# First attention of a two-layer decoder on eight cores: scores of two heads in the two row halves of the array, null values folded with the output weights, next queries and keys turned early

## Chip, cores and metric

One Trainium2 chip (trn2), one program on all 8 of its cores, two cores to each of 4 batches. The metric is the device time in microseconds of the slowest core, the median of the runs.

## The reference, cut to what matters

Two decoder layers on x (4 x 512 tokens x 128): layer 0 has an attention of 16 heads of 64 with two null keys and values per head, a cross attention over 77 context tokens, and 160 experts of width 64; layer 1 has an attention of 16 heads of 8, a cross attention and 8 experts of width 256. The change is in the attention of layer 0:

```python
xn = (x - mu) * rsqrt(var + LN_EPS) * gamma
q, k, v = heads(xn @ w_q), heads(xn @ w_kv, first half), heads(xn @ w_kv, second half)
k = concatenate([null_k, k]); v = concatenate([null_v, v])      # 2 null keys per head
q = l2norm(q) * q_scale; k = l2norm(k) * k_scale
sim = einsum('bhid,bhjd->bhij', q, k) * 8 - |j - (i + 2)| * slope[h]
sim = where(j > i + 2, -max, sim)
out = softmax(sim) @ v
x = x + concat_heads(out) @ w_out
```

## The kernel before

`stage_attention_0` (line 387) computes this for all 512 tokens of a batch on each core. Each engine runs its own instruction list; they meet only through semaphores. Products of fp32 matrices are split: a high part in fp32r and the remainder, three products (lines 278 to 280). Products of plain fp32 operands (values, null values) are issued as two passes each.

**Ahead of the loop.** The weights are split (ScalarE high, GpSimd low, line 529); TensorE projects the four token tiles; ScalarE squares, copies keys and values (lines 623 to 636); VectorE copies queries, sums squares, inverts the norms and scales queries and keys of pairs 0 and 1 to unit length (`unit`, line 490). GpSimd clears eight half-empty query tiles (line 575), makes the distance table `dist` (576, 579), and then the constants of later stages.

**The pair of heads.** 128 columns of q or k are a pair g of heads. They are transposed (line 888) into a bank of a ring of three PSUM banks, and ScalarE and VectorE make the high and the low half (queries 652 and 780, keys 657 and 786). For queries, each head has a tile of its own, in which the other head's 64 rows are zero, so that a product over 128 rows gives one head's scores.

**The head.** The loops over h have scoring two heads ahead (`AHEAD`), probabilities in three buffers (`RP`).
- TensorE `score(h, n)`, n = 0, 1, 2: causal row tiles i = 0 to 3 with 130, 258, 386 and 514 keys; a bank holds 512, so tile 3 is cut into 2 and 512 columns. Five chunks, three products each.
- VectorE `score` (796): scores plus bias, negated, with the row minimum, to `sc`. GpSimd makes the bias of each head from `dist` and its slope and copies the null keys in (`head_constants`, 535 to 539).
- ScalarE `exp` (666) with the row sums, VectorE `invert` (807), GpSimd `normalize` (546).
- TensorE `transpose_probs` (925): ten 128 x 128 transposes in three groups through the same ring; copied out by ScalarE (674) and VectorE (814).
- TensorE `values` (939), once a pair: the two heads write the lower and the upper 64 partitions of a bank. `gather_nulls` (559), `pair_nulls` (948), `null_rows` (680) and `pair_end` (955) add, for each pair, the null keys' probabilities times the null values.
- `output_high` (684), `output_low` (801) split the pair's output; six pairs are projected in iteration 15 and two at the end (`project`).

`uses` (470) writes the ring's order out by hand, and `ring_bank` waits for the use three places earlier to be taken out. SP issues the loads in program order and waits at the null values until GpSimd has cleared their tile (570), ahead of the small loads of later stages (520).

## Time and profile before

| | us |
|---|---|
| median of 3 runs (lowest, highest) | 465.94 (464.93, 466.90) |
| the profiled execution | 467.87 |
| span of its slowest core, core 7 | 466.6 |
| spans of the 8 cores | 458.3 to 466.6 |
| busy on core 7: TensorE, VectorE, ScalarE, GpSimd | 379.5, 305.4, 283.2, 259.2 |

Times in the rows are us from the start of core 7's span, durations of one instruction partly in ns. A matmul's row overlaps the next one's; what a group of them costs is read from start to start. The granted clock is given as a share of 2.4 GHz.

### The profile page before, as it was taken

Reading aid. Unit: us, or ns where it says so; the run is one execution under the profiler, and the core shown is the slowest. Engines: PE = TensorE matmul, PEld = TensorE weight load, DVE = VectorE, ACT = ScalarE, POOL = GpSimd, SP = SyncE. Lnnn points to the kernel's source line nnn. Section 1 sums busy time; section 2 is a strip of 40 time slices with the busy share of each in tenths; the row PEclk is TensorE's granted clock in tenths of the full one; section 3 lists DMA queues with packets and bytes.
Section 4 is the critical chain, followed back from the end, with each engine's and each line's share of the span. In section 5 each row is a group of like instructions: output and inputs, shape, how many; then the busy total and the mean of one; then the engine's idle time right before and its main releaser. Section 6 shows DMA issues by size and latency. Waiting matters only on the chain.

```text
span 466.6 us, 6541 instructions; the slowest of 8 cores (458.3 to 466.6 us)
## 1 busy us (share of the span) xinstructions
PE 379.5 (81%) x2124; PEld 273.6 (59%) x2124; DVE 305.4 (65%) x680; ACT 283.2 (61%) x558; POOL 259.2 (56%) x311
## 2 busy tenths in 40 slices
PE   0396998999999957769899999999747676777796
PEld 0274885667666634657567777776424444545686
DVE  6668755677765246756566555557937788365696
ACT  3376746766666213448978888887513787455463
POOL 3698655555544123234587777777951434295064
PEclk9998568999999988859999999999985899989799
DMA  7132000000000000034333322211016000000000
GB/s 178 46 47 44 2 0 1 0 2 1 1 3 0 1 0 0 4 88 113 91 90 91 91 86 75 77 36 43 24 38 232 0 3 0 1 2 1 1 1 11
DMA packets 28518, 17.85 MB, mean 38 GB/s; under 512 B 3580, under 2 KB 27588, under 8 KB 28484
## 3 DMA queue, kind: packets, MB, share of 16 engines
q1 hardware_dynamic: 28484, 17.43, 13.7%
q8 instruction: 17, 0.28, 0.3%
q14 instruction: 17, 0.14, 0.1%
HBM read 17.29 MB, written 0.13 MB: 37 GB/s over the span
## 4 chain that ended last, share of the span: by engine, by line
PE 53%; DVE 17%; POOL 13%; ACT 8%; issue 7%; DMA 1%; POOLq 0%; DVEq 0%; ACTq 0%
PE ps L278 11%; PE ps L279 10%; PE ps L280 10%; PE ps L939 5%; DVE ln_out L345 4%; POOL f_hl L1407 3%; PE ps L925 3%; POOL f_wl L1402 3%; POOL a_prob L1670 2%; POOL f_wl L217 2%; PE ps L955 2%; DVE f_val L2082 2%; PE ps L1843 1%; ACT a_prob L666 1%; POOL ln_rstd L352 1%
## 5 line engine op out<-in xcount | busy, mean ns | idle before, releaser
L1402 POOL TENSOR_TENSOR f_wl<-f_raw,f_wh 128x1024 fp32r<-128x1024 f32 (+1 forms) x25 | 53.4, 2136 | 17.3 <-ACT f_wh L1491 17.3
L1407 POOL TENSOR_TENSOR f_hl<-f_hid,f_hh 128x1024 fp32r<-128x1024 f32 x20 | 49.1, 2455 | 21.6 <-ACT f_hh L1498 21.5
L546 POOL TENSOR_SCALAR a_prob<-a_prob,a_rsum 128x130 f32<-128x130 f32 (+1 forms) x64 | 33.8, 546 | 45.3 <-DVE a_rsum L807 45.3
L1523 ACT ACTIVATE f_act_h<-ps 128x512 f32<-128x512 f32 x80 | 47.2, 607 | 18.9 <-PE ps L280 18.6
L666 ACT ACTIVATE a_prob<-a_sc,a_nmax 128x130 f32<-128x130 f32 (+1 forms) x64 | 35.9, 561 | 33.1 <-DVE a_nmax L796 32.7
L1538 DVE TENSOR_TENSOR f_hid<-f_act_h,ps 128x1024 f32<-128x1024 f32 x40 | 47.0, 1216 | 11.2 <-PE ps L1436 11.2
L1542 DVE TENSOR_TENSOR f_hl<-f_hid,f_hh 128x1024 fp32r<-128x1024 f32 x20 | 29.5, 1474 | 32.6 <-ACT f_hh L1498 32.6
L278 PE MATMUL ps<-f_xh,f_wh 128*128 128x512 f32 (+1 forms) x112 | 44.4, 396 | 2.9 <-POOL f_wl L1402 2.6
L1498 ACT ACTIVATE f_hh<-f_hid 128x1024 fp32r<-128x1024 f32 x40 | 42.7, 1066 | 5.5 <-DVE f_hid L1538 5.2
L796 DVE CUSTOM_DVE_ANT_0 a_sc<-ps,a_bias 128x130 f32<-128x130 f32 (+1 forms) x64 | 30.2, 491 | 22.6 <-PE ps L280 17.2
L279 PE MATMUL ps<-f_xh,f_wl 128*128 128x512 f32 (+1 forms) x112 | 41.9, 374 | 0.0
L280 PE MATMUL ps<-f_xl,f_wh 128*128 128x512 f32 (+1 forms) x112 | 41.6, 372 | 0.0
L278 PE MATMUL ps<-f_hh,f_wh 128*128 128x512 f32 x80 | 34.2, 428 | 4.3 <-POOL f_wl L1402 2.2
L358 PE MATMUL ps<-ident,ln_out 128*128 128x128 f32 x20 | 6.3, 403 | 37.0 <-DVE ln_out L345 37.0
L1670 POOL TENSOR_SCALAR a_prob<-a_prob,a_rsum 128x256 f32<-128x256 f32 (+1 forms) x32 | 18.3, 586 | 30.5 <-DVE a_rsum L1718 30.5
L352 POOL TENSOR_TENSOR ln_rstd<-ln_var_eps,mhalf 128x4 f32<-128x4 f32 (+1 forms) x7 | 6.5, 930 | 46.8 <-DVE ln_var_eps L320 29.9
L280 PE MATMUL ps<-f_hl,f_wh 128*128 128x512 f32 x80 | 31.6, 395 | 0.0
L279 PE MATMUL ps<-f_hh,f_wl 128*128 128x512 f32 x80 | 31.4, 392 | 0.0
L278 PE MATMUL ps<-a_kh,a_qh 128*128 128x130 f32 (+4 forms) x80 | 30.1, 376 | 1.2 <-POOL a_kl L539 1.2
L278 PEld LDWEIGHTS ps<-f_xh,f_wh 128*128 128x128 f32 x112 | 22.4, 200 | 11.5 <-POOL f_wl L1402 5.8
L925 PE MATMUL ps<-ident,a_prob 128*128 128x128 f32 x160 | 27.5, 290 | 0.8 <-ACT a_pt L674 0.8
L279 PE MATMUL ps<-a_kh,a_ql 128*128 128x130 f32 (+4 forms) x80 | 27.2, 340 | 0.0
(345 smaller groups left out, 1042.3 us busy)
## 6 DMA issues: line engine op xcount, KB each, us to landing
f_raw<-in_expert_gates SPq DMA_DIRECT2D x20, 256.0 KB, 3.0
f_raw<-in_expert_downs SPq DMA_DIRECT2D x20, 256.0 KB, 3.4
f_dense<-in_dense_pairs SPq DMA_DIRECT2D x4, 768.0 KB, 9.1
a_qn<-in_L_attn_w_q SPq DMA_DIRECT2D x1, 512.0 KB, 5.2
a_kn<-in_L_attn_w_kv SPq DMA_DIRECT2D x1, 512.0 KB, 8.2
a_vv<-in_L_attn_w_kv SPq DMA_DIRECT2D x1, 512.0 KB, 9.1
a_vv<-in_L_attn_w_out SPq DMA_DIRECT2D x1, 512.0 KB, 5.4
x_resid<-in_x SPq DMA_DIRECT2D x1, 256.0 KB, 3.6
```

The source lines that it names most:

```text
L278: pe.matmul(out, lh, rh, start=start, stop=False, skip_group_check=skip)
L279: pe.matmul(out, ll, rh, start=False, stop=False, skip_group_check=skip)
L280: return pe.matmul(out, lh, rl, start=False, stop=stop, skip_group_check=skip)
L546: last = pool.tensor_scalar(prob[:, h % RP, i, 0:keys(i)], prob[:, h % RP, i, 0:keys(i)], rsum[:, h % RP, i:i + 1], 0.0, ALU.mult, ALU.add)
L666: act.activation(prob[:, r, i, 0:keys(i)], sc[i][:], ACT.Exp, scale=-1.0, bias=nmax[:, r, i:i + 1], accum_out=sums[:, r, i:i + 1]).then_in ...
L796: v.tensor_tensor_reduce(sc[i][:], slot(i), bias[h % 2][:, S - P - i * P:NK], -1.0, 3.0e38, ALU.add, ALU.min, nmax[:, h % RP, i:i + 1]).th ...
L925: last = pe.transpose(ps[:, bank, at:at + P], prob[:, h % RP, i, NULLS + kt * P:NULLS + (kt + 1) * P], k.ident[:])
L1402: pool.tensor_tensor(wl[n % WR][:, cols, :], raw[n % WR][:, cols, :], wh[n % WR][:, cols, :].bitcast(F32), ALU.subtract).then_inc(s["low_o ...
L1407: pool.tensor_tensor(hl[u % (R // 2)][:], hid[u % (R // 2)][:], hh[u % (R // 2)][:].bitcast(F32), ALU.subtract).then_inc(s["hl_odd"], 1)
L1498: act.activation(hh[u % (R // 2)][:], hid[u % (R // 2)][:], ACT.Copy).then_inc(s["hh_done"], 1)
L1523: act.activation(act_h[w % RA // 2][:, w % 2, :], k.bank(HB[w % len(HB)]), ACT.Silu).then_inc(s["act_done"], 1)
L1538: v.tensor_tensor(hid[u % (R // 2)][:], act_h[u % (RA // 2)][:], ps[:, first:first + 2, :], ALU.mult).then_inc(s["hid_done"], 1)
```

## The change

- Scores are made for a pair at once: query tiles hold both heads, each matmul takes 64 rows, alternating between the lower and the upper half, each half writing two banks of its own. Tile 3 is cut into 126 and 388 columns. The slope is taken out of the bias: keys (and null keys) are divided by it, VectorE adds `dist` itself and multiplies by minus the slope, writing into the probabilities' buffers, of which there are four; the exponential works in place.
- Null values: 32 rows of null probabilities (16 heads x 2) are gathered over the whole loop; null values, laid out with zeros, are multiplied once with the output weights (16 matmuls) ahead of the loop, and one matmul adds the result ahead of the last projection.
- An iteration is a pair; scoring is one pair ahead; the transposes of the next-but-one pair's queries and keys come after the first values and after the first probability groups. GpSimd scales queries as well as keys from pair 2 on; reciprocals come for two row tiles of both heads. One bank holds the pair's output, where there were two.
- The clearing of query tiles, the biases and the two late loads of null values go; two loads come ahead of the output weights'.

Core of the diff, indented eight columns less (removed functions stand above; removed lines are mostly left out here):

```diff
-    AHEAD = 2
-    RP = 3
+    RP = 4
...
+kscale_of = sb("kscale_of", [P, PAIRS])
...
-nv = sb("nv", [4, PAIRS, P])
+nv_raw = sb("nv_raw", [H0 * NULLS, 2, HD0])
+nv_pad = sb("nv_pad", [P, PAIRS * (H0 * NULLS + 2 * NULLS)])
+nv_out = sb("nv_out", [H0 * NULLS, D])
...
-qh, ql = ([[sb(f"{n}{r}{e}", [P, S], F32R) for e in range(2)] for r in range(2)] for n in ("qh", "ql"))
+qh, ql = ([sb(f"{n}{r}", [P, S], F32R) for r in range(2)] for n in ("qh", "ql"))
...
-RING, OB, YB, TOK = (3, 4, 5), (6, 7), 0, (1, 2)
-SLOT = (0, keys(0), 512, 2 * 512 - NULLS)
...
+RING, OB, YB, TOK = (4, 5, 6), 7, 0, (1, 2)
+SLOT = (512, 512 + keys(0), 0, keys(2))
+FIRST_PART = 512 - keys(2)
+def slot(i, e, lo=0, hi=None):
+    at = 2 * 512 * e + SLOT[i]
+    return flat_ps[:, at + lo:at + (keys(i) if hi is None else hi)]
...
+for g in range(PAIRS):
+    later = g + 2 < PAIRS
+    uses += [("q", g + 2)] * later + [("a", 2 * g), ("b", 2 * g)] + [("k", g + 2)] * later + [("c", 2 * g)]
+    uses += [("a", 2 * g + 1), ("b", 2 * g + 1), ("c", 2 * g + 1)]
+uses.append(("n", 0))
...
+            for two, null in enumerate((nk_raw, nv_raw)):
+                sp.dma_start(null[:, half, :],
+                             d["L0_attn_null_kv"].rearrange("h (n two) d -> two (h n) d", two=2)[two]).then_inc(s["loaded"], 16)
...
-        sp.wait_ge(s["nulls"], 1)
-        nvp = d["L0_attn_null_kv"].rearrange("(g e) (n two) d -> e two n g d", two=2, e=2)
-        for e in range(2):
-            sp.dma_start(nv[2 * e:2 * e + 2, :, e * HD0:(e + 1) * HD0], nvp[e, 1]).then_inc(s["nv_in"], 16)
-        sp.wait_ge(s["nv_in"], 16 * 2)
...
+        def null_keys(g):
+            if g >= 2:
+                pool.wait_ge(s["tile_scored"], TILES * (g - 1))
+            pool.tensor_copy(kh[g % 2][:, 0:NULLS], nkh[:, g, :].bitcast(F32))
+            pool.tensor_copy(kl[g % 2][:, 0:NULLS], nkl[:, g, :].bitcast(F32)).then_inc(s["null_keys"], 1)
...
+        def normalize_pair(g):
+            pool.wait_ge(s["rs_ready"], 2 * g + 1)
+            normalize(2 * g, (0, 1))
+            normalize(2 * g + 1, (0, 1))
+            pool.wait_ge(s["rs_ready"], 2 * g + 2)
+            for h in (2 * g, 2 * g + 1):
+                normalize(h, (2, 3)).then_inc(s["normalized"], 1)
+                gather_nulls(h)
+        def unit_pair(g):
+            unit(pool, 0, g).then_inc(s["q_unit"], 1)
             unit(pool, 1, g).then_inc(s["k_unit"], 1)
...
+        unit_pair(2)
+        normalize_pair(0)
+        for g in range(PAIRS - 1):
+            if g + 3 < PAIRS:
+                unit_pair(g + 3)
+            if g + 2 < PAIRS:
+                null_keys(g + 2)
+            normalize_pair(g + 1)
...
+        act.wait_ge(s["nv_zero"], 1)
+        act.wait_ge(s["nk_done"], 1)
         for half in range(2):
...
+            last = act.activation(own_columns(half), by_pair(half, 1), ACT.Copy)
+        last.then_inc(s["nv_pad_done"], 1)
...
+        act.wait_ge(s["nv_folded"], 1)
+        act.activation(nv_out[:], ps[0:H0 * NULLS, OB, 0:D], ACT.Copy).then_inc(s["nv_out_ready"], 1)
...
-            for e in range(2):
-                rows = slice(e * HD0, (e + 1) * HD0)
-                last = act.activation(qh[g % 2][e][rows, :], ps[rows, ring("q", g), :], ACT.Copy)
-            last.then_inc(s["qhi_ready"], 1)
+            act.activation(qh[g % 2][:], k.bank(ring("q", g)), ACT.Copy).then_inc(s["qhi_ready"], 1)
...
-            act.activation(prob[:, r, i, 0:keys(i)], sc[i][:], ACT.Exp, scale=-1.0,
...
+        def exp(g, i, e):
+            r = (2 * g + e) % RP
+            act.wait_ge(s["tile_scored"], g * TILES + 2 * i + e + 1)
+            act.activation(prob[:, r, i, 0:keys(i)], prob[:, r, i, 0:keys(i)], ACT.Exp, scale=-1.0,
                            bias=nmax[:, r, i:i + 1], accum_out=sums[:, r, i:i + 1]).then_inc(s["exp_done"], 1)
...
-            act.wait_ge(s["pair_done"], g + 1)
-            act.activation(oh[g], k.bank(OB[g % 2]), ACT.Copy).then_inc(s["oh_ready"], 1)
+            act.wait_ge(s["pv_c"], g + 1)
+            act.activation(oh[g], k.bank(OB), ACT.Copy).then_inc(s["oh_ready"], 1)
...
+        for g in range(PAIRS):
+            scored = g + 1 < PAIRS
+            if scored:
+                exp(g + 1, 0, 0)
+                exp(g + 1, 0, 1)
+            if g + 2 < PAIRS:
+                prepare_q(g + 2)
+            if scored:
+                exp(g + 1, 1, 0)
+                exp(g + 1, 1, 1)
+            evacuate(2 * g)
+            if scored:
+                exp(g + 1, 2, 0)
+            if g + 2 < PAIRS:
+                prepare_k(g + 2)
+            if scored:
+                exp(g + 1, 2, 1)
+            if g:
+                output_high(g - 1)
+            evacuate(2 * g + 1)
+            if scored:
+                exp(g + 1, 3, 0)
+                exp(g + 1, 3, 1)
+        act.wait_ge(s["nptr"], 1)
+        act.activation(pn[:], ps[0:H0 * NULLS, ring("n", 0), :], ACT.Copy).then_inc(s["npt_evac"], 1)
...
+        for h, slope in enumerate(slopes):
+            v.memset(kscale_of[h % 2 * HD0:(h % 2 + 1) * HD0, h // 2:h // 2 + 1], 1.0 / slope)
...
+        step(v.tensor_scalar(kscale_of[:], kscale_of[:], kscale[:, 0:1], None, ALU.mult))
...
+            last = v.tensor_tensor(nk_s[rows, :, :], by_pair(half, 0),
+                                   kscale_of[rows, :].unsqueeze(2).to_broadcast([HD0, PAIRS, NULLS]), ALU.mult)
+        step(last)
+        step(v.tensor_copy(nkh[:], nk_s[:]))
+        v.tensor_tensor(nkl[:], nk_s[:], nkh[:].bitcast(F32), ALU.subtract).then_inc(s["nk_done"], 1)
...
-            for e in range(2):
-                rows = slice(e * HD0, (e + 1) * HD0)
-                last = v.tensor_tensor(ql[r][e][rows, :], ps[rows, ring("q", g), :], qh[r][e][rows, :].bitcast(F32), ALU.subtract)
-            last.then_inc(s["qst_ready"], 1)
+            v.tensor_tensor(ql[g % 2][:], k.bank(ring("q", g)), qh[g % 2][:].bitcast(F32), ALU.subtract).then_inc(s["qst_ready"], 1)
...
+        def score(g, i):
+            v.wait_ge(s["score"], 3 * g + max(i, 1))
+            for e in range(2):
+                h = 2 * g + e
+                if i == 0 and h >= RP:
+                    v.wait_ge(s["ptr_c"], h - RP + 1)
+                    v.wait_ge(s["ptok_ready"], h - RP + 1)
+                v.tensor_tensor_reduce(prob[:, h % RP, i, 0:keys(i)], slot(i, e), dist[:, S - P - i * P:NK], -slopes[h], 3.0e38,
+                                       ALU.add, ALU.min, nmax[:, h % RP, i:i + 1]).then_inc(s["tile_scored"], 1)
...
+        def invert(g, half):
+            v.wait_ge(s["exp_done"], g * TILES + (half + 1) * TILES // 2)
+            if half == 0 and g >= 2:
+                v.wait_ge(s["normalized"], 2 * (g - 1))
+            rows, at = slice(2 * g % RP, 2 * g % RP + 2), slice(2 * half, 2 * half + 2)
+            v.reciprocal(rsum[:, rows, at], sums[:, rows, at]).then_inc(s["rs_ready"], 1)
...
+        for g in range(PAIRS):
+            scored = g + 1 < PAIRS
+            if scored:
+                score(g + 1, 0)
+            if g:
+                invert(g, 1)
+            if scored:
+                score(g + 1, 1)
+            if g + 2 < PAIRS:
+                prepare_q(g + 2)
+            if scored:
+                score(g + 1, 2)
+            evacuate(2 * g, 1)
+            if g + 2 < PAIRS:
+                prepare_k(g + 2)
+            evacuate(2 * g, 2)
+            if scored:
+                invert(g + 1, 0)
+                score(g + 1, 3)
+            if g:
+                output_low(g - 1)
+            evacuate(2 * g + 1, 1)
+            evacuate(2 * g + 1, 2)
         output_low(PAIRS - 1)
...
+        pe.wait_ge(s["w_low"], 4)
+        for g in range(PAIRS):
+            for half in range(2):
+                last = pe.matmul(ps[0:H0 * NULLS, OB, 0:D], nv_pad[:, g * H0 * NULLS:(g + 1) * H0 * NULLS],
+                                 wo[half][:, g, :].bitcast(F32), start=(g + half == 0), stop=(g == PAIRS - 1 and half == 1))
+        last.then_inc(s["nv_folded"], 1)
...
+        def score(g, n):
...
+                pe.wait_ge(s["null_keys"], g + 1)
+                if g:
+                    pe.wait_ge(s["tile_scored"], TILES * g)
+            if n == 2:
+                pe.wait_ge(s["tile_scored"], TILES * g + 4)
+            for i, lo, hi in (((0, 0, keys(0)), (1, 0, keys(1))), ((2, 0, keys(2)), (3, 0, FIRST_PART)), ((3, FIRST_PART, NK),))[n]:
                 tile = slice(i * P, (i + 1) * P)
-                last = split_product(pe, slot(i, lo, hi), (qh[r][e][:, tile], ql[r][e][:, tile]),
-                                     (kh[r][:, lo:hi], kl[r][:, lo:hi]))
+                for part, (left, right) in enumerate(((qh, kh), (ql, kh), (qh, kl))):
+                    for e in range(2):
+                        rows = slice(e * HD0, (e + 1) * HD0)
+                        last = pe.matmul(slot(i, e, lo, hi), left[r][rows, tile], right[r][rows, lo:hi],
+                                         start=(part == 0), stop=(part == 2))
             last.then_inc(s["score"], 1)
...
+            if n == 0:
+                if g:
+                    pe.wait_ge(s["o_ready"], g)
+                else:
+                    pe.wait_ge(s["nv_out_ready"], 1)
...
+        def null_rows():
+            pe.wait_ge(s["ptok_ready"], H0)
+            bank = ring_bank("n", 0)
             for i in range(NT):
-                last = pe.transpose(ps[0:4, bank, i * P:(i + 1) * P], ptok[g % 2][:, i, :], k.ident[:])
+                last = pe.transpose(ps[0:H0 * NULLS, bank, i * P:(i + 1) * P], ptok[:, i, :, :].rearrange("p h n -> p (h n)"), k.ident[:])
             last.then_inc(s["nptr"], 1)
-        def pair_end(g):
-            pe.wait_ge(s["npt_evac"], g + 1)
-            if g == 0:
-                pe.wait_ge(s["nv_in"], 16 * 2)
-            pe.matmul(k.bank(OB[g % 2]), nv[:, g, :], pn[:], start=False, stop=True,
-                      skip_group_check=True).then_inc(s["pair_done"], 1)
...
+        for g in range(PAIRS + 1):
+            scored, turned = g + 1 < PAIRS, g < PAIRS
+            if scored:
+                score(g + 1, 0)
+            if g:
+                values(g - 1, 0)
+            if g + 2 < PAIRS:
+                prepare_q(g + 2)
+            if scored:
+                score(g + 1, 1)
+            if turned:
+                transpose_probs(2 * g, 0)
+                transpose_probs(2 * g, 1)
+            if g + 2 < PAIRS:
+                prepare_k(g + 2)
+            if g:
+                values(g - 1, 1)
+            if turned:
+                transpose_probs(2 * g, 2)
+            if scored:
+                score(g + 1, 2)
+            if g:
+                values(g - 1, 2)
+            if turned:
+                transpose_probs(2 * g + 1, 0)
+                transpose_probs(2 * g + 1, 1)
+                transpose_probs(2 * g + 1, 2)
+            if g == PAIRS - 1:
+                null_rows()
+                pe.wait_ge(s["tile_scored"], TILES * PAIRS)
+                for done in range(PAIRS - 2):
+                    project(done)
         project(PAIRS - 2)
+        pe.wait_ge(s["npt_evac"], 1)
+        pe.matmul(k.bank(YB), nv_out[:], pn[:], start=False, stop=False, skip_group_check=True)
```

## Rows read from the trace of the kernel before

**Rows 1.** Busy time in three windows of one pair of heads each: us, engines (instructions), clock.
```profile
108.50:121.20 12.70, 12.30 (x81) 8.63 (x81) 9.23 (x28) 8.57 (x24) 7.17 (x15) 1.00 0.01 1
...
sum 38.20, PE 37.06 PEld 26.04 DVE 27.41 ACT 25.84 POOL 20.34; mean PE 12.35 PEld 8.68 DVE 9.14 ACT 8.61 POOL 6.78
```

**Rows 2.** Longest wait in the same three pairs: us in total, times, longest.
```profile
POOL a_prob L546 <- DVE a_rsum L807: 15.6, 6, 2.8
```

**Rows 3.** Timeline of TensorE over one pair: start, us, group, [idle before].
```profile
99.99 0.60 PE L948 MATMUL ps<-ident,a_ptok 128*4 128x128 f32 x4 [0.37 <-DVE a_kl L786]
100.34 0.31 PE L278 MATMUL ps<-a_kh,a_qh 128*128 128x130 f32 x1
...
101.22 1.08 PE L939 MATMUL ps<-a_pt,a_vv 128*64 128x512 f32 x4
102.23 0.66 PE L925 MATMUL ps<-ident,a_prob 128*128 128x128 f32 x4
...
103.08 0.42 PE L278 MATMUL ps<-a_kh,a_qh 128*128 128x386 f32 x1
...
103.72 0.25 PE L279 MATMUL ps<-a_kh,a_ql 128*128 128x2 f32 x1
...
104.01 0.87 PE L939 MATMUL ps<-a_pt,a_vv 128*64 128x384 f32 x4
104.80 0.55 PE L925 MATMUL ps<-ident,a_prob 128*128 128x128 f32 x3
105.11 0.48 PE L278 MATMUL ps<-a_kh,a_qh 128*128 128x512 f32 x1
...
105.97 0.87 PE L939 MATMUL ps<-a_pt,a_vv 128*64 128x256 f32 x8
106.77 0.55 PE L925 MATMUL ps<-ident,a_prob 128*128 128x128 f32 x3
107.25 1.12 PE L955 MATMUL ps<-a_pn,a_nv 4*128 4x512 f32 x2
108.30 0.33 PE L278 MATMUL ps<-a_kh,a_qh 128*128 128x130 f32 x1
```

**Rows 4.** Timeline of TensorE ahead of the loop, at its start and its end.
```profile
45.63 0.84 PE L888 MATMUL ps<-ident,a_qn 128*128 128x128 f32 x4 [4.42 <-DVE a_qn L490]
...
50.62 0.46 PE L278 MATMUL ps<-a_kh,a_qh 128*128 128x130 f32 x1
...
54.94 0.31 PE L278 MATMUL ps<-a_kh,a_qh 128*128 128x130 f32 x1
...
60.47 0.45 PE L278 MATMUL ps<-a_kh,a_qh 128*128 128x130 f32 x1 [1.16 <-POOL a_kl L539]
...
61.90 1.06 PE L925 MATMUL ps<-ident,a_prob 128*128 128x128 f32 x4
...
150.36 1.08 PE L939 MATMUL ps<-a_pt,a_vv 128*64 128x512 f32 x4
...
167.05 0.40 PE L280 MATMUL ps<-a_out,a_wo_h 128*128 128x512 f32 x1
```

**Rows 5.** Timeline of VectorE ahead of the loop: the low halves of the first queries.
```profile
48.36 1.38 DVE L780 TENSOR_TENSOR a_ql<-ps,a_qh 64x512 fp32r<-64x512 f32 x2
```

**Rows 6.** Windows of two and of five us, columns as in rows 1.
```profile
46.00:48.00 2.00, 1.70 (x8) 0.90 (x7) 2.00 (x3) 1.32 (x3) 1.80 (x3) 0.50 0.00 0
72.00:74.00 2.00, 1.09 (x8) 0.97 (x8) 1.96 (x5) 0.70 (x4) 0.95 (x4) 0.80 0.00 0
370.00:375.00 5.00, 3.17 (x20) 2.08 (x18) 4.14 (x14) 4.14 (x12) 2.29 (x4) 1.00 0.00 0
```

**Rows 7.** Groups by line and form, same three pairs: busy us, mean ns of one.
```profile
L490 DVE TENSOR_TENSOR a_qn<-a_qn,a_sq 128x512 f32<-128x512 f32 x3 | 2.0, 681 | 0.0
L535 POOL TENSOR_SCALAR a_bias<-a_dist 128x514 f32<-128x514 f32 x6 | 3.8, 626 | 0.3
L490 POOL TENSOR_TENSOR a_kn<-a_kn,a_sq 128x512 f32<-128x512 f32 x2 | 2.1, 1048 | 0.2
```

More of the change, by code:

```diff
@@ L542, in normalize @@
-                def normalize(h):
-                    pool.wait_ge(s["rs_ready"], h + 1)
-                    for i in range(NT):
+                def null_keys(g):
[3 more added lines that the diff above has]
+                    pool.tensor_copy(kl[g % 2][:, 0:NULLS], nkl[:, g, :].bitcast(F32)).then_inc(s["null_keys"], 1)
+                def normalize(h, tiles):
+                    for i in tiles:
@@ L799, in output_low @@
                 def output_low(g):
                     v.wait_ge(s["oh_ready"], g + 1)
[L801 to L807 removed]
+                    v.tensor_tensor(ol[g], k.bank(OB), oh[g].bitcast(F32), ALU.subtract).then_inc(s["o_ready"], 1)
```

242 lines of the change are left out of this document (59 added, 183 removed).

## Prediction

> **What bounds the kernel now.** I read the windows first, then the waits, then TensorE's timeline over one pair of heads and around the loop's ends, and last the groups by line. All parts that the diff touches lie in the first attention, which ends at 167.5 us of the 466.6 us span; what follows starts from its output, so it moves as a block. The heads go in pairs, three pairs in 38.2 us (the windows are cut where ScalarE starts to copy a pair's output), and TensorE is busy for 12.35 us of 12.73 at a granted clock of 1.00, the upper level of 2.4 GHz; VectorE has 9.14, ScalarE 8.61, GpSimd 6.78 us of work in a pair [rows 1]. GpSimd waits 15.6 us in three pairs for the reciprocal sums that start a normalization [rows 2]: it is not late, it is fed late. So TensorE is the bound of this loop, and what a pair costs is read off its timeline, start to start [rows 3]:
> - scores of one head: 100.34 to 101.22, 103.08 to 104.01 and 105.11 to 105.97, thus 0.88 + 0.93 + 0.86 = 2.67 us; two heads 5.34;
> - values of the pair: 101.22 to 102.23, 104.01 to 104.80, 105.97 to 106.77, thus 2.60 us;
> - the null keys' probabilities: four small transposes with a wait of 0.37 us ahead of them, 0.72 us in all up to 100.34, and the product with the null values, 107.25 to 108.30, 1.05 us;
> - the rest, 12.73 - 5.34 - 2.60 - 1.77 = 3.0 us: 20 transposes of probabilities and 8 of queries and keys.
>
> The loop over seven pairs of scoring runs from 60.47 to 150.36 us, 89.9 us or 12.84 a pair [rows 4].
>
> **The change, part by part.**
>
> *Null values.* The 0.72 and the 1.05 us go from every pair. In their place: one group of four transposes and one product at the end (1.4 us, by the same rows), and a fold of null values with output weights ahead of the loop: 16 products of 128 columns in two passes each. Two passes of 512 columns took 1.05 us [rows 3], so 32 of 128 take an estimated 4.2 us. They go where TensorE now idles for 4.42 us before 45.63 [rows 4], from about 42.5 us, when the last values have been copied out, to 46.7. The first query transposes come 1.1 us later, but their products' first reader on VectorE starts only at 48.36 [rows 5], after four unit scalings, so I cost it at nothing. If the clock were at its lower level there (0.50 in 46 to 48 us, [rows 6]) the fold would take 1.43/0.88 = 1.6 times as long (ratio of the same first score group at 60.47 to 61.90 and at 100.34 to 101.22, [rows 3, 4]), end at 49.3, and cost up to 2.5 us. The other way, a TensorE that does not idle may keep the upper level; bounds +2.5 and -1.
>
> *Scores of two heads in two row halves.* Instruction count: 5 chunks x 3 parts x 2 heads = 30 as before, but with 64 rows each, alternating halves. The 2-column chunk becomes 126 columns, tile 3 thus 126 + 388; the columns stay 3 x 1288 per head. What two halves cost together, no row shows. The nearest is the values group, where two heads write different column halves: four passes of 512 columns in 1.01 us, against two passes of 512 in 1.05 us for the null product, which uses one part of the array [rows 3]. So two column halves run side by side. From the values groups (1.01 us for 2 x 512 columns per half, 0.79 for 2 x 384) a pass costs 0.86 ns per column and each visit to that form about 0.13 us on top. At half of that per column (these are one-pass products) 3864 columns take 1.7 us a pair: the lower bound. Upper bound with side-by-side streams but weight loads one after another: the 2-column products follow each other in (104.01 - 103.72)/2 = 0.145 us, x 30 = 4.35 us. I take 2.7, nearer to the lower, because the values visits show no serial loads. The Trainium skill, "TensorE: Matmul & The Clock Gate", Part 3 (The mechanism), says that products in different row groups start a few ns apart and that only loads for another row group overlap a running product; by it the scores would be at the lower bound, and the trace agrees as far as column halves go, for rows no run here shows it yet.
>
> The three score groups become visits of a form of their own between transposes (full array) and values (column halves): 3 x 0.13 = 0.4 us a pair more. The Trainium skill, "TensorEngine Tiling (Array Packing)", Tiling Modes (Key Properties), speaks against the change here: each change of tiling mode drains the engine. The 0.13 us on top of a values visit is what the trace shows of it; left out, the sum would be 0.4 us a pair lower.
>
> TensorE per pair: 12.73 - 1.77 - 5.34 + 2.7 + 0.4 = 8.7 us.
>
> *The other engines* [rows 1, 5, 7]. VectorE: one query split of 0.69 us in place of two, and the query scaling (0.68) goes to GpSimd: 9.14 - 1.37 = 7.8 us. The score reduction is the same work from the same banks; it now writes where the exponentials lie. GpSimd: no more bias, 2 x 0.63 us, but a second scaling of 1.05: 7.17 - 1.25 + 1.05 = 7.0. ScalarE: one query split and the null rows fewer, about 7.5.
>
> *Order.* Scoring reaches only one pair ahead and score banks are single, so the four engines now hand work on inside one period. I followed one iteration by these durations: VectorE waits for the first score group (0.8 us, in part covered by its last copies), for ScalarE's halves of queries and of keys (0.5 us each); the reciprocals of the last two tiles come only after the next pair's first score tiles, and the normalized first head is due just when TensorE has done the second score group. That makes 7.8 + 1.5 = 9.3 us on VectorE, beyond TensorE's 8.7. A period of 9.3 us is what I take; ends for this case 8.3 (waits covered) and 10.3 (each wait a half longer, scores at 4.35). Gain: 7 x (12.84 - 9.3) = 24.8 us.
>
> *Prologue.* The queries' low halves at 48.36 take one instruction of 0.69 us, not two [rows 5], so the scores start at about 49.8 instead of 50.62. Now one head's scores at the low clock take 50.62 to 54.94, 4.32 us, two heads' reach 59.3, and the third head waits until 60.47 for GpSimd's null keys [rows 4]. After, one pass of 4.3 us for both heads (side by side at half the clock; VectorE's reading of the first tiles lies inside it) plus VectorE's last two tiles (2 x 0.62) puts the loop's start at 55.3: gain 5 us (ends 1 and 6). The waits added to ScalarE before its squares (for the null copies) delay it by about 1 us, which its waits for TensorE in the projection take up; 8 clearings of query halves, 3.9 us of GpSimd, lie ahead of constants nobody waits for, so nothing. Sixteen tiny VectorE fills lie in its wait for the input. SP issues two more small loads and, no longer waiting for a cleared tile, the other stages' loads some 10 us earlier; these are read after 167 us, nothing.
>
> *End.* From 150.36 to 167.5 us now 17.1 us. After, the six early projections, values, split, last projections stay, two null products fewer and one null product more, which lies beside the last split; first head's normalization is later. Gain 0.5 us.
>
> **Sum:** 24.8 + 5 + 0.5 = 30.3 us off the profiled execution's 467.9, 437.6; it ran 1.9 us over the median of the runs, so **436 us** against 465.9.
>
> **Rivals.**
> 1. *Row halves do not run side by side*, or the change does not do what it says. Scores then cost 5.34 less the 2-column products (about 0.6), 4.7 us, TensorE 10.7 and the period about 11.1; prologue 1.2. Gain 12.2 + 1.2 + 0.5 = 14: 452 us. For it: no row shows row halves at once. Against: column halves do.
> 2. *The handing-on binds harder*, GpSimd or VectorE late in each iteration, period 10.8: 14.3 + 5 + 0.5 = 20: 446 us. For: no slack from pair to pair. Against: no engine but TensorE is over 7.8 us.
> 3. *Slower: the clock.* In the loop TensorE would idle some 0.6 us in 9, and waits pushed the clock down before: 0.80 in 72 to 74 us, around 0.9 us of idle [rows 6]. If the whole loop ran at 1.2 GHz, a pair would take 8.7 x 1.63 = 14.2 us on TensorE, 7 x 1.4 = +9.5, less 5.5 elsewhere but about 2 more at the end: 472 us. It decides from a period of 12.84 + 5.5/7 = 13.6 us, with the low level for nine tenths of the loop. Against: at 370 to 375 us TensorE was busy for 3.17 us of 5 at 1.00 [rows 6].
>
> **Chances.** Forecast 0.73, rival 1 0.14, rival 2 0.09, rival 3 0.04 (of it 0.03 truly slower, the rest near no change). The range: 8.3 us a period with 6 in the prologue gives 467.9 - 38.3 - 1.9 = 428; at the other side 10.3 gives 443, and it reaches to rival 2 and into rival 1: 428 to 449. A measurement of this kernel tells about 0.5% (2.3 us) from no change; faster by more than that 0.94, within it 0.03, slower 0.03.
>
> **What would show it.** Right: TensorE's score matmuls with 64 rows, starting in twos some ns apart, a pair of heads every 9 to 9.7 us, TensorE no longer at 97% and VectorE over 80% busy in the loop, no 4x512 product in the loop, the loop's start near 55 us. Rival 1: score starts one after another, TensorE still over 95% busy. Rival 2: side by side, yet TensorE idle over 2 us a pair before the first probability transposes, released by GpSimd. Rival 3: granted clock 0.5 in the loop. Fold: query transposes at 46.7 us, and if after 48.5, the 2.5 us are paid. The forecast is wrong if the period is above 10.3 us or the time outside 428 to 449.

## The result, and the profile after

The changed kernel takes **444.25 us** (median of 4 runs, 443.86 to 444.70) against 466.42 us for the kernel before on the same chip (4 runs, 464.93 to 467.48): a ratio of 0.9533, interval 0.9508 to 0.9557. It is 22.2 us faster where 30 were forecast. 444.25 lies in the range of 428 to 449, 8 us above the 436 named. Ratios here and below compare the runs in which no die was granted a clearly lower clock; on the chip that ran e9 to e12 a part of the cores was granted 0.88 or so in nearly every run, those of the kernel before too (median 478.4 us), so these four have no ratio and are read from the other cores.

The profiled execution took 444.7 us, core 2 spanning 443.5. Section 1 of its page has busy time, share of the span and instructions of each engine; the clock line comes from its section 2, in tenths for 40 slices:

```profile
PE 353.1 (80%) x2115; PEld 253.0 (57%) x2115; DVE 294.0 (66%) x685; ACT 274.0 (62%) x544; POOL 250.7 (57%) x293
...
PEclk9998969999989798599999999999956999989699
```

TensorE has 26 us less to do, VectorE 11. A window of one pair, columns as in [rows 1], here from one pair's first scores to the next pair's:

```profile
96.93:106.76 9.83, 9.00 (x74) 6.05 (x75) 7.41 (x26) 7.53 (x23) 6.82 (x15) 1.00 0.01 2
```

A pair now takes 9.83 us, TensorE is busy for 9.00 of them and waits for 0.83, at a clock of 1.00. TensorE's timeline of that pair, to be held against [rows 3]:

```profile
96.93 0.33 PE L939 MATMUL ps<-a_kh,a_qh 64*128 64x130 f32 x2 [0.82 <-DVE a_nmax L797]
97.07 0.30 PE L939 MATMUL ps<-a_kh,a_ql 64*128 64x130 f32 x2
97.18 0.30 PE L939 MATMUL ps<-a_kl,a_qh 64*128 64x130 f32 x2
...
97.82 1.08 PE L966 MATMUL ps<-a_pt,a_vv 128*64 128x512 f32 x4
98.83 0.66 PE L903 MATMUL ps<-ident,a_qn 128*128 128x128 f32 x4
99.41 0.44 PE L939 MATMUL ps<-a_kh,a_qh 64*128 64x386 f32 x2
...
100.43 0.98 PE L949 MATMUL ps<-ident,a_prob 128*128 128x128 f32 x7
101.25 0.60 PE L903 MATMUL ps<-ident,a_kn 128*128 128x128 f32 x4
101.78 0.87 PE L966 MATMUL ps<-a_pt,a_vv 128*64 128x384 f32 x4
102.58 0.55 PE L949 MATMUL ps<-ident,a_prob 128*128 128x128 f32 x3
103.05 0.45 PE L939 MATMUL ps<-a_kh,a_qh 64*128 64x388 f32 x2
...
103.78 0.87 PE L966 MATMUL ps<-a_pt,a_vv 128*64 128x256 f32 x8
104.58 1.35 PE L949 MATMUL ps<-ident,a_prob 128*128 128x128 f32 x10
106.76 0.33 PE L939 MATMUL ps<-a_kh,a_qh 64*128 64x130 f32 x2 [0.83 <-DVE a_nmax L797]
```

Read start to start: the three score groups take 0.89 + 1.02 + 0.73 = 2.64 us for both heads. Two products of 130 columns take 0.11 us together (97.07 to 97.18), which is what one product took in the kernel before (100.48 to 100.60 on its core 7). In the single records of the trace the two products of such a twosome start 3 to 6 ns apart for 126, 386 and 388 columns, and 24 to 35 ns apart in most of those with 130 and 258. Values take 2.61, as they did. The rest, 9.00 - 2.64 - 2.61 = 3.75 us, is 28 transposes.

What were these before? [Rows 3] show the scores of one head, 2.67 us, and the prediction doubles them. But TensorE's timeline of the kernel before (core 7) has the other head of the same pair a little ahead, between transposes alone:

```profile
95.57 0.33 PE L278 MATMUL ps<-a_kh,a_qh 128*128 128x130 f32 x1
...
96.37 0.60 PE L925 MATMUL ps<-ident,a_prob 128*128 128x128 f32 x4
...
97.17 0.43 PE L278 MATMUL ps<-a_kh,a_qh 128*128 128x386 f32 x1
...
98.04 0.55 PE L925 MATMUL ps<-ident,a_prob 128*128 128x128 f32 x3
98.34 0.47 PE L278 MATMUL ps<-a_kh,a_qh 128*128 128x512 f32 x1
...
99.12 0.49 PE L925 MATMUL ps<-ident,a_prob 128*128 128x128 f32 x3
```

Its scores took 0.80 + 0.87 + 0.78 = 2.45 us. So two heads took 5.12 us and not 5.34, and the 28 transposes 12.73 - 5.12 - 2.60 - 1.77 = 3.24 us and not 3.0.

The idle 0.82 has VectorE's row minima (L797) behind it. VectorE's timeline ahead of it:

```profile
92.94 0.56 DVE L816 COPY a_pt<-ps 128x384 f32<-128x384 f32 x1 [0.96 <-PE ps L966]
93.41 0.74 DVE L786 SCALAR_TENSOR_TENSOR a_kl<-ps,a_kscale_of,a_kh 128x512 fp32r<-128x512 f32 x1
94.94 0.56 DVE L816 COPY a_pt<-ps 128x384 f32<-128x384 f32 x1 [0.79 <-PE ps L966]
95.42 0.17 DVE L809 RECIPROCAL a_rsum<-a_sums 128x4 f32<-128x4 f32 x1
95.50 0.66 DVE L797 CUSTOM_DVE_ANT_0 a_prob<-ps,a_dist 128x514 f32<-128x514 f32 x1
...
96.09 0.69 DVE L797 CUSTOM_DVE_ANT_0 a_prob<-ps,a_dist 128x514 f32<-128x514 f32 x1
```

The copy of probability group c (94.94) waits 0.79 us for TensorE's values (L966). It writes over `pt`, which the previous pair's third values read; they start at 103.78 in the pair above, so at 93.95 one period earlier. Behind the copy stand tile 3's two reductions, 95.50 to 96.9; and TensorE's next first scores wait for all eight reductions of the pair before. The waits from 57.2 to 126.4 us (total, times, longest) have it in every pair: TensorE's longest, 2.95 us, lies ahead of the loop's first scores, and the other six are 0.82 or 0.83 each.

```profile
DVE a_pt L816 <- PE ps L966: 11.3, 12, 1.4
PE ps L939 <- DVE a_nmax L797: 7.9, 7, 3.0
```

**The time from row to row**, both profiled executions. The first scores start at 50.73 (before: 50.62), the loop at 57.22 (60.47), its last values at 126.40 (150.36), and the last output projection ends about 144.5 (167.45). So of 23.0 us, 3.3 came ahead of the loop and 20.7 from seven pairs (69.2 us against 89.9), and 1.0 was lost at the end (18.1 against 17.1). What follows took 299.0 us, as before. These are the slowest cores. Core 7 spent 89.9 us in the seven pairs before, the others 87.6 to 88.7, since its clock was low for longer (0.80 at 72 to 74 us, [rows 6]); by the medians of the cores, first scores to loop, loop and end took 9.3, 87.8 and 17.8 us before (without core 7) and 6.5, 69.0 and 18.0 after, the end counted up to the transposes that follow the projection.

### The profile page after: what moved, and what is told of

It reads as the page before. It is cut to its first block, busy times and chain, and to the rows that moved or that the text cites. A ratio compares the mean times of both kernels' runs of the same rounds, so it can differ in the third digit from the quotient of the medians.

```text
span 443.5 us, 6401 instructions; the slowest of 8 cores (436.1 to 443.5 us)
## 1 busy us (share of the span) xinstructions
PE 353.1 (80%) x2115; PEld 253.0 (57%) x2115; DVE 294.0 (66%) x685; ACT 274.0 (62%) x544; POOL 250.7 (57%) x293
## 4 chain that ended last, share of the span: by engine, by line
PE 52%; DVE 18%; POOL 13%; issue 8%; ACT 6%; DMA 1%; POOLq 0%; DVEq 0%; ACTq 0%
PE ps L278 10%; PE ps L280 9%; PE ps L279 9%; PE ps L966 4%; PE ps L939 4%; DVE ln_out L345 4%; POOL f_hl L1441 3%; PE ps L949 3%; POOL f_wl L1436 3%; POOL a_prob L1704 2%; POOL f_wl L217 2%; PE ps L903 2%; DVE f_val L2116 2%; PE ps L1877 1%; POOL ln_rstd L352 1%
## 5 line engine op out<-in xcount | busy, mean ns | idle before, releaser
L662 ACT ACTIVATE a_prob<-a_prob,a_nmax 128x130 f32<-128x130 f32 (+3 forms) x64 | 35.4, 555 | 7.9 <-DVE a_nmax L797 7.9
L797 DVE CUSTOM_DVE_ANT_0 a_prob<-ps,a_dist 128x130 f32<-128x130 f32 (+3 forms) x64 | 28.2, 483 | 1.7 <-PE ps L939 1.7
L816 DVE COPY a_pt<-ps 128x384 f32<-128x384 f32 x32 | 17.0, 553 | 17.5 <-PE ps L966 16.9
L949 PE MATMUL ps<-ident,a_prob 128*128 128x128 f32 x160 | 24.8, 296 | 1.5 <-POOL a_prob L547 1.5
L358 PEld LDWEIGHTS ps<-ident,ln_out 128*128 128x128 f32 x20 | 3.2, 172 | 38.9 <-DVE ln_out L345 38.1
```

Of the source, the lines that this page charges most:

```text
L662: act.activation(prob[:, r, i, 0:keys(i)], prob[:, r, i, 0:keys(i)], ACT.Exp, scale=-1.0, bias=nmax[:, r, i:i + 1], accum_out=sums[:, r, i ...
L949: last = pe.transpose(ps[:, bank, at:at + P], prob[:, h % RP, i, NULLS + kt * P:NULLS + (kt + 1) * P], k.ident[:])
```

## The experiments

Whole times spread here, since each core's projection and later layers run at the clock granted just then. So beside the ratios I read, on each core of a profiled run, the start of the first scores, of the loop (the second pair's first scores), of the last pair's first scores and of the transposes that follow the output projection. Medians over the cores granted 0.925 or more on average, us:

| kernel | first scores to loop | first iteration | period after it | last first scores to output | all |
|---|---|---|---|---|---|
| before | - | - | - | - | 114.9 |
| changed | 6.49 | 10.01 | 9.83 | 27.8 | 93.5 |
| e1 tile 3 before copy | 6.54 | 10.43 | 9.33 | 26.1 | 89.7 |
| e2 heads in turn | 6.55 | 10.05 | 9.85 | 29.2 | 95.0 |
| e3 values together | 6.54 | 10.03 | 9.94 | 24.2 | 90.5 |
| e4 prologue reductions | 5.04 | 10.14 | 9.83 | 28.6 | 93.2 |
| e5 GpSimd after first units | 6.48 | 10.15 | 9.83 | 27.1 | 93.2 |
| e6 turned late | 6.49 | 10.81 | 11.73 | 28.3 | 104.3 |
| e7 before, no null values | - | - | - | - | 107.0 |
| e8 fold left out | 6.54 | 10.03 | 9.83 | 28.5 | 94.3 |
| e9 three orders | 5.05 | 9.77 | 9.33 | 26.1 | 88.3 |
| e10 all values together | 5.05 | 9.27 | 10.33 | 24.6 | 90.6 |
| e11 whole rows | 7.13 | 9.49 | 11.37 | 28.5 | 102.4 |
| e12 last values together | 5.04 | 9.48 | 9.33 | 24.6 | 85.8 |

### The missed ring: e1

```diff
                     if g + 2 < PAIRS:
                         prepare_k(g + 2)
-                    evacuate(2 * g, 2)
                     if scored:
                         invert(g + 1, 0)
                         score(g + 1, 3)
+                    evacuate(2 * g, 2)
```

> One edit to the changed kernel: VectorE reduces tile 3 of the next pair before it copies out the third group of the even head, not after. My theory: the period of 9.83 us is a ring: the last values of the previous pair end, only then may that copy write (0.79 us of wait), tile 3 stands behind it, and TensorE's next scores wait 0.83 us for tile 3. The wait then goes: period 9.0 to 9.1 us, seven pairs, 5 to 5.5 us off 444.3, so 439. Rival: TensorE's work sets the period and the wait only moves to the transposes of the odd head (their bank is freed later): under 1.5 us, 443 or more.

Measured: ratio 0.9442 (0.9382 to 0.9502) to the kernel before, and a period of 9.33 us. TensorE no longer waits at the first scores. Two rows of TensorE's timeline, core 3:

```profile
92.78 0.55 PE L949 MATMUL ps<-ident,a_prob 128*128 128x128 f32 x3 [0.23 <-DVE a_pt L816]
93.25 0.33 PE L939 MATMUL ps<-a_kh,a_qh 64*128 64x130 f32 x2
```

The wait of 0.82 is gone and one of 0.23 for the late copy has come in; busy time is now 9.11 in 9.33. So the period did not come down to the 9.0 or 9.1 us that I expected, and the gain is 4.2 us by the ratios (3.8 by the table), not 5 to 5.5. The ring itself is shown: 0.5 us in each of five periods. The end adds 1.7 by the medians, of which 1.0 is the ring's: it took 27.1 us on four cores of the changed kernel, granted 1.00 from 120 to 136 us, 28.5 or 28.6 on the other four, granted 0.89 there, and in e1 26.1 on all eight. The first iteration took 0.4 longer.

### The halves side by side: e11, e2

```diff
-                                rows = slice(e * HD0, (e + 1) * HD0)
+                                rows = slice(0, P)
```

In e11 each product spans both heads' 64 rows, so each head's scores are the sum of both heads'. The columns and the number of products stay.

> Every score product of the changed kernel over all 128 rows instead of 64, so that two products can't run at once (each head's scores become the sum of both heads'; the number of products and columns stays). The scores of a pair took 2.64 us with the halves side by side; one after the other they should take twice that, about 5.3 us as in the kernel before, so the period grows from 9.83 by up to 2.6 us to 12.4, and the time from 444.5 to about 461 us (444.5 + 7 x 2.4 - ...; at the start another 2 us). The rival, that the products didn't overlap and the gain came from the fewer folded columns, has them stay at 2.6 us and the time at 444.5 us.

Measured, core 2, first TensorE's timeline, then a window of one pair:

```profile
97.80 0.39 PE L939 MATMUL ps<-a_kh,a_ql 128*128 128x130 f32 x2
98.03 0.39 PE L939 MATMUL ps<-a_kl,a_qh 128*128 128x130 f32 x2
```

```profile
86.19:97.56 11.37, 10.54 (x75) 8.00 (x75) 7.60 (x26) 7.53 (x23) 6.83 (x15) 1.00 0.00 0
```

Two products of 130 columns now take 0.23 us, not 0.11. TensorE has 10.54 us of work in a pair, not 9.00, and the period is 11.37: concurrency is worth **1.54 us a pair** and 8.9 us in all by the medians (102.4 - 93.5), 8.0 between the fastest cores (100.5 and 92.5). I expected up to 2.6 a pair. The score groups take 1.56 + 1.75 + 1.25 = 4.56 us (86.19 to 87.75, 89.17 to 90.92, 93.33 to 94.58), 1.92 more than side by side, and the transposes cost less, 10.54 - 4.56 - 2.61 = 3.37 us and not 3.75: scores over whole rows have the transposes' form of the array. The other 5.12 - 4.56 = 0.56 us of the saving in scores doesn't come from concurrency; the products of 2 columns are what went, but no run takes them alone.

Does it matter that the products of two heads alternate?

```diff
-                        for part, (left, right) in enumerate(((qh, kh), (ql, kh), (qh, kl))):
-                            for e in range(2):
+                        for e in range(2):
+                            for part, (left, right) in enumerate(((qh, kh), (ql, kh), (qh, kl))):
```

> One edit to the changed kernel: each chunk's three score products are issued for the lower half, then for the upper half, instead of in turn. The products, their halves and columns stay. Theory: two row halves run together only when they are issued in turn, so a pair's scores go from 2.64 us to about twice that, less one overlap per chunk: 4.4 to 5 us; as the scores lie on the ring, 7 x 2 = 12 to 16 us more, 456 to 460. Rival: what the change saved on scores is the two-column product and the shorter order, not the halves side by side: under 3 us more.

Measured: ratio 0.9503 (0.9471 to 0.9536), period 9.85. In TensorE's timeline the matmuls start in the same twos, although three of one head are issued ahead of three of the other:

```profile
94.89 0.31 PE L939 MATMUL ps<-a_kh,a_ql 64*128 64x130 f32 x2
95.00 0.31 PE L939 MATMUL ps<-a_kl,a_qh 64*128 64x130 f32 x2
```

My expectation failed: three products deep, the order in which the kernel issues them makes no difference to the starts. What puts them in this order the trace doesn't say.

### What the parts bring: e7, e6

e7 is the kernel **before** with the null values' part left out (null transposes, their copies, the null product); null keys stay.

```diff
-            if h % 2:
-                uses.append(("n", h // 2))
...
-                    if h % 2:
-                        null_rows(h // 2)
-                    elif h:
+                    if h % 2 == 0 and h:
...
-                    if h % 2:
-                        pair_nulls(h // 2)
-                    elif h:
-                        pair_end(h // 2 - 1)
```

> The kernel before with the null values' part left out (transposes of null probabilities, their copy and the product with the null values; the null keys stay in scores and softmax, the null values are missing in the output). It prices what folding once can save. Theory: TensorE is the bound, so all of 1.77 us a pair goes: period 12.73 to 10.96, 8 x 1.77 = 14 us off 466.4, 452. Rival: the products' time is hidden behind another ring, under 7 us.

Measured: ratio 0.9816 (0.9774 to 0.9858), 8.6 us, where I expected 14, and a period of 12.03 instead of 12.73, which makes 4.9 us in seven pairs. By the medians of the cores the loop from its third head's scores to its last values fell from 87.8 to 82.2 us and the stretch behind it from 17.8 to 14.9. TensorE's work fell to 10.7 us in a pair, but a wait took the larger part back. From its timeline:

```profile
97.28 0.30 PE L278 MATMUL ps<-a_kh,a_qh 128*128 128x130 f32 x1 [1.27 <-POOL a_kl L537]
```

GpSimd's copies of the null keys stand behind its normalization and become the next bound, 0.7 us below the old one. Alone, this part of the change brings 0.7 of its 1.77 us a pair.

e6 is the changed kernel with the queries and keys of the next-but-one pair turned behind the transposes of the even head's probabilities, and their splits on the other engines moved likewise (the ring's order with them):

```diff
-            uses += [("q", g + 2)] * later + [("a", 2 * g), ("b", 2 * g)] + [("k", g + 2)] * later + [("c", 2 * g)]
+            uses += [("a", 2 * g), ("b", 2 * g), ("c", 2 * g)] + [("q", g + 2), ("k", g + 2)] * later
```

> The changed kernel with the queries and keys of the next-but-one pair turned late in an iteration on all engines (after the third score group, keys after the last values), their ring places too. Theory: TensorE's next scores then wait for the keys' low half, which comes after tile 3 on VectorE: 0.5 to 1 us a pair, six pairs, 3 to 6 us more, 447 to 450. Rival: they were early enough for it not to matter, or the two waits of VectorE for ScalarE's halves go and it gains: 441 to 444.5.

Measured: ratio 0.9756 (0.9730 to 0.9783), a period of 11.73. Its waits from 57.96 to 127.6 us:

```profile
DVE a_pt L815 <- PE ps L964: 14.5, 10, 2.0
...
PE ps L947 <- DVE a_kl L785: 8.4, 6, 1.4
```

The odd head's third transposes need the ring bank that the keys' low halves are read from. Against this one late order, turning early is worth 10.8 us (104.3 - 93.5), more than the side-by-side scores, and than the 3 to 6 us I had put on it.

### The start: e4, e5, e8

```diff
                 for i in range(NT):
                     score(0, i)
-                    if i % 2:
-                        invert(0, i // 2)
+                invert(0, 0)
+                invert(0, 1)
```

> One edit to the changed kernel: for the first pair VectorE reduces all four tiles of both heads before any reciprocal. Theory: it stood 1.32 us waiting for ScalarE's exponentials, so the loop starts at about 55.8 us instead of 57.2, TensorE's clock falls less, and the first transposes come 1.5 to 3 us earlier: 441.5 to 443. Rival: the exponentials set it, as ScalarE is busy from 52.8 to 58.1 without a long gap: under 0.7 us.

Measured: ratio 0.9498 (0.9470 to 0.9527). First scores to loop fell from 6.49 to 5.04 us on most cores (5.93 on the two at the lowest clock), because VectorE no longer waits 1.32 us for ScalarE's exponentials ahead of tile 2. But of the 1.45 us only 0.3 show at the output (93.2 against 93.5), as more of its cores took the longer of two times behind the last first scores (27.1 or 28.6 us by core, in the changed kernel as well). The whole time doesn't tell it from no gain.

```diff
-                pool.wait_ge(s["rnorm_ready"], 1)
+                pool.wait_ge(s["k_unit_first"], 2)
```

> One edit to the changed kernel: GpSimd starts scaling the third pair's queries and keys only when VectorE has scaled those of the first two. Theory: both engines' two-input operations slow each other (VectorE's 1.45 to 1.57 us beside GpSimd, 0.69 alone), so two of VectorE's four take half: 0.8 to 1.6 us off, 442.7 to 443.5. Rival: GpSimd's other work up to 46.3 us does the same harm and ScalarE's exponentials set the loop's start: under 0.5 us.

This one asks why VectorE's four unit scalings took 5.0 us, not 4.1. VectorE's timeline in the changed kernel, then in e5 (core 2 of each):

```profile
44.33 0.69 DVE L495 TENSOR_TENSOR a_qn<-a_qn,a_sq 128x512 f32<-128x512 f32 x1
44.94 1.57 DVE L495 TENSOR_TENSOR a_kn<-a_kn,a_sq 128x512 f32<-128x512 f32 x1
46.43 1.53 DVE L495 TENSOR_TENSOR a_qn<-a_qn,a_sq 128x512 f32<-128x512 f32 x1
47.89 1.53 DVE L495 TENSOR_TENSOR a_kn<-a_kn,a_sq 128x512 f32<-128x512 f32 x1
49.34 0.68 DVE L781 TENSOR_TENSOR a_ql<-ps,a_qh 128x512 fp32r<-128x512 f32 x1
```

```profile
44.42 1.57 DVE L495 TENSOR_TENSOR a_qn<-a_qn,a_sq 128x512 f32<-128x512 f32 x1
45.92 0.68 DVE L495 TENSOR_TENSOR a_kn<-a_kn,a_sq 128x512 f32<-128x512 f32 x1
46.52 0.68 DVE L781 TENSOR_TENSOR a_ql<-ps,a_qh 128x512 fp32r<-128x512 f32 x1
```

And GpSimd's in e5:

```profile
41.35 4.09 POOL L381 TENSOR_SCALAR_AFFINE_SELECT f_select<-f_select 24x1024 bf16<-24x1024 bf16 x3
...
46.68 1.05 POOL L495 TENSOR_TENSOR a_qn<-a_qn,a_sq 128x512 f32<-128x512 f32 x1 [0.84 <-DVE a_kn L495]
```

Ratio 0.9492 (0.9466 to 0.9519), an interval that overlaps the changed kernel's (0.9508 to 0.9557), so a gain in the whole time is not shown. The same instruction takes 0.68 us where GpSimd idles and mostly 1.53 to 1.57 where it works (the first of the four has 0.69 in both kernels); the last unit came down from 1.53 to 0.68, where I had expected two of them to; the middle two lie beside constants that GpSimd had begun already. In e9, where those ended at 45.57, three of the four take 0.68 or 0.69. The instruction at 46.52 reads one operand from PSUM and isn't slowed by GpSimd's scaling beside it. The Trainium skill, "SBUF — State Buffer", section SBUF: two separate sides, has VectorE and GpSimd take turns at a shared port pair, also where a VectorE instruction has two inputs there and GpSimd's reads there too. These rows agree as far as they go, the 0.69 as well if VectorE began it first.

e8 leaves 14 of the 16 fold products out, those of seven pairs' null values:

```diff
-                for g in range(PAIRS):
+                for g in range(PAIRS - 1, PAIRS):
```

> The changed kernel with 14 of the 16 products of the fold left out (only the last pair's null values reach the output). Theory: the fold, 42.9 to 47.1 us, lies in TensorE's idle time and costs nothing: within 0.5 us of 444.3. Rival: it delays the first query transposes (47.15 against 45.63 us before): 1 to 1.5 us less without it. Second rival: without it TensorE is idle and its clock falls before the first scores: 1 to 3 us more.

Measured: ratio 0.9538 (0.9510 to 0.9566). The fold costs nothing. It also changes the clock: from 46 to 48 us the granted clock was 0.88 to 1.00 on the eight cores with the fold and 0.50 on all eight without it, and the first query transposes on the slowest core took 0.67 us and 1.11. No run shows time gained by that: first scores to loop took 6.49 us with it and 6.54 without.

### Other orders: e3, e10, e9, e12

```diff
                         values(g - 1, 0)
+                        values(g - 1, 1)
+                        values(g - 1, 2)
...
-                    if g:
-                        values(g - 1, 1)
...
-                    if g:
-                        values(g - 1, 2)
```

> One edit to the changed kernel: TensorE does all three value groups of the previous pair right after the first scores. Theory: this frees the buffers that VectorE's copies wait for, and takes four changes of form out (about 0.13 us each): TensorE's work 9.0 to 8.5 us, the 0.83 us of wait gone, period 8.6 to 8.8, 7 to 8 us off, 437. Rival: the later second score group comes later to VectorE, and what is won at the copies is lost there: within 2 us of 444.3.

Measured: ratio 0.9439 (0.9408 to 0.9471), but not for the reason given. The period is 9.94; the copies no longer wait, and now the queries come later: TensorE's first scores still wait for VectorE (7.1 us in 7 pairs), and the waits of VectorE for ScalarE's high halves grew from 4.1 us in the loop to

```profile
DVE a_ql L781 <- ACT a_qh L652: 10.6, 6, 2.2
...
PE ps L939 <- DVE a_nmax L797: 7.1, 7, 2.1
```

All of the gain is at the end, 24.2 us instead of 27.8.

e9 joins e1, e4 and e5; e10 is e9 with e3; e12 is e9 with e3's order in the last full iteration alone (`g == PAIRS - 1`).

> Three edits of order together on the changed kernel: tile 3's reductions ahead of the copy of group c (alone -4.2 us), the four reductions of the first pair ahead of its reciprocals (alone -0.6 us in its segment), GpSimd's second unit scaling after the first of VectorE (alone -0.8 us in its segment). If they act at separate places (loop, start, start), the sum is 444.5 - 4.2 - 0.6 - 0.8 = 438.9 us, a period of 9.33 us and 0.5 to 1.5 us less between the first unit scaling and the loop. If the start's gains only let the loop start into a wait on GpSimd's normalisation, it stays at 440.3.

> The three edits of order with the values together in every iteration. Alone this one traded the wait of group c's copy for one on the low parts of the next queries (1.95 us a pair). If that wait is a ring of its own, the period stays at 9.9 us whatever VectorE's order is, and the time is 440 us, as with the edit alone; if it came from VectorE's order of copies and reductions, the period falls to 9.0 and the time to 436 us.

> The same three edits, and in the last full iteration alone the values of all three groups right after the last pair's first scores. With values together in every iteration the stretch from the last pair's first scores to y_T was 24.2 us against 28.6 us in the changed kernel, but the loop kept a period of 9.93 us. If the gain of the end belongs to the last iteration alone, this kernel has both: a period of 9.33 us and an end shorter by 1 to 2 us than that of the three edits alone (26.1 us with the first of them), so 437 to 438 us. If that gain came from the whole loop's shape, the time is that of the three edits alone, 438.9 us.

e9: first scores to output 88.3 us, 5.2 less than the changed kernel, by the parts foreseen (period 9.33, start 5.05). e10 met neither expectation: its period grew to 10.33, as TensorE's third transposes now wait for the copies that were put behind tile 3's reductions. Its waits:

```profile
DVE a_ql L781 <- ACT a_qh L652: 11.8, 6, 2.3
...
PE ps L949 <- DVE a_pt L816: 7.2, 6, 1.2
```

e12 has both gains: 85.8 us, 7.7 less. TensorE's timeline behind the last full iteration, e9 first, then e12:

```profile
117.57 1.08 PE L966 MATMUL ps<-a_pt,a_vv 128*64 128x512 f32 x4
120.06 0.99 PE L949 MATMUL ps<-ident,a_prob 128*128 128x128 f32 x7 [1.41 <-POOL a_prob L547]
```

```profile
117.03 2.37 PE L966 MATMUL ps<-a_pt,a_vv 128*64 128x512 f32 x16
119.52 1.31 PE L949 MATMUL ps<-ident,a_prob 128*128 128x128 f32 x10
```

TensorE waited 1.41 us for GpSimd's normalization; now the other values lie there. In span the cores granted 0.925 or more have medians of 440.5 us (changed), 435.1 (e1), 433.6 (e9) and 431.5 (e12), with 462.4 to 462.5 for the kernel before beside e1, e9 and e12. So e12 is the fastest of all, some 9 us under the changed kernel by this measure and 7.7 by the segments. A ratio with an interval there is for e1 alone.

## Why the prediction was right or wrong

- **The bound before** (TensorE, 12.35 of 12.73 us): right. Less work for it shortened the pair from 12.73 to 9.83 us.
- **Scores side by side**, 2.7 + 0.4 for visits: the scores measured 2.64 (right) and e11 shows the concurrency. The lower bound of 1.7 us, half of 0.86 ns per column, is nearly met by the long products and missed by the short ones: two of 386 columns took 0.18 us (99.69 to 99.87; 0.17 at that rate), two of 126 took 0.11 (100.11 to 100.22; 0.05 at that rate). The Trainium skill, "TensorE: Matmul & The Clock Gate", Part 3 (The mechanism), has products in different row groups start about 4 ns apart: the 3 to 6 ns of the products of 126, 386 and 388 columns agree, the 24 to 35 ns of most with 130 and 258 do not.
- **Changes of form**: forecast 0.4 us. e11, which takes them out, has the transposes 3.75 - 3.37 = 0.38 us shorter: right. The Trainium skill, "TensorEngine Tiling (Array Packing)", Tiling Modes (Key Properties), says that a change of tiling mode drains the engine; the 0.38 us agree with it.
- **TensorE's sum** is 9.0, not 8.7. The prediction doubled the 2.67 us of one head where the other took 2.45, so it took the transposes for 3.0 us when they were 3.24: 0.2 of the 0.3 missing. For the other 0.1 (3.37 us of transposes in e11 against 3.24) there is no run.
- **The period of 9.3**: this is the step that failed. I put the bound on VectorE, with 7.8 us of work and 1.5 of waits for scores and halves. VectorE worked 7.4, and what set the period was a ring that I had not followed: third values, copy of group c, tile 3's reductions, next first scores. It cost 0.5 us a pair by e1. The 9.83 us are 9.00 of TensorE's work and 0.83 of its waiting for that ring, where the forecast had 8.7 and 0.6: 7 x 0.53 = 3.7 us of the 4.1 us missing in the loop; the first iteration, at a clock of 0.50 up to 62 us, has the rest. In e1 the period is 9.33, the number forecast, but by luck: there TensorE, with 9.11 us of work, is the bound. The sign "VectorE over 80% busy" failed too (7.42 of 9.83 us, 75%). That the time lies in the range is owed to the 10.3 us a pair that it reaches to, which stood for longer waits of VectorE and not for this ring.
- **Prologue, 5 us**: measured 3.3. VectorE's low halves began at 49.34, not 48.36, since three of its four scalings, beside GpSimd's work, took 1.53 to 1.57 us (1.22 to 1.25 before); the first reciprocal, which waits 1.32 us for ScalarE, stands ahead of tile 2 (e4: 1.45 us). I had VectorE's last two tiles follow at once. Against that, scores at half the clock, which I had allowed for, did not come: the clock was 1.00 from 48 to 56 us and the first group started at 0.11 us per two products.
- **Null values**: forecast 12.4 us over seven pairs as a part of the sum. e7 shows 4.9 in seven pairs and 8.6 in all for it alone in the old order, so the terms don't add: this edit alone runs into the next wait, and only with the others does the loop give up 20.7.
- **Fold at nothing**: right (42.85 to 47.1 us forecast 42.5 to 46.7; e8).
- **End, 0.5 us gain**: core 0 took 27.1 us from the last first scores to the output, the slowest core 28.6. On core 0, at 1.00 from 120 to 136 us, last values to last projection took the 16.6 us of the forecast; on core 2, at 0.89 there, 18.1. Four cores had the one and four the other.
- **Rivals.** 1 (no concurrency, 452 us) is false; e11, which makes it true, is 8.9 us slower than the change, 453 us, with a period of 11.37 (forecast 11.1): its price was right. 2 (period 10.8) is false as such, since TensorE idles 0.83 us, not over 2, and not for GpSimd. 3 (clock) is false for the loop: 1.00 from 70 to 120 us.

In all 4.1 us are missing in the loop, 1.7 at the start and 1.5 at the end: the 7.3 us between the forecast 30.3 and the 23.0 of the rows. The medians differ by 22.2.

## What to carry to other kernels

When an edit takes work from the bound engine, write out every ring of waits in one iteration, also those through a buffer that is written over (here the copy that waited for the previous pair's last reader), and look at what stands behind each waiting instruction: moving one copy behind two reductions gave 0.5 us a pair. An order that helps in one place can cost in another (e3 in the loop and at the end), so try it in each stage alone. Compare stages from row to row on several cores where whole times spread by the clock.

## What the runs showed of the hardware

- Two row halves of the array took their fp32r products side by side, issued in turn or three by three (e2): 0.11 us per two products of 130 columns against 0.23 over whole rows (e11). With 126 columns it was 0.11 as well, with 386 0.18.
- Score groups of another form between the transposes made the transposes of a pair 0.38 us longer (3.75 against 3.37 us, e11).
- A VectorE product of two SBUF operands, 128 x 512, took 0.68 us alone and mostly 1.53 to 1.57 beside GpSimd's work; with one operand in PSUM it stayed at 0.68 (e5).
- With TensorE kept busy by a fold ahead of it, the stretch from 46 to 48 us had a granted clock of 0.88 to 1.00, and 0.50 without (e8), and on the slowest core four transposes took 0.67 us instead of 1.11. The whole time did not change.
